# Two transfers between the tenth and the eleventh of 24 in a decoder layer's attention stage

## The chip, the cores and the metric

The kernel runs on one core of a Trainium2 chip. The metric is the device time of one execution in microseconds (us). A core has a matrix engine (TensorE, PE in the profile; its weight loads are PEld), three engines for elementwise work (VectorE or DVE, ScalarE or ACT, GpSimd or POOL), an engine SP that issues DMA transfers here, and 16 DMA engines that carry them out. The engines run their own instruction streams and wait for one another by semaphores.

## The reference

A decoder layer over x of shape 16 x 256 x 512, in float32:

```python
x = x + attention(layernorm(x), q, k, v, o)          # 16 heads of 32, causal, 256 tokens
x = x + xattn(ctx, ctx, layernorm(x), ssm_kernel, D) # 32 groups of 8 channels
x = x + ffn(layernorm(x), w_gate_up, w_down)         # weights and activations rounded to 8-bit steps
```

The middle part multiplies context channels in pairs (kv[i,j] = k[i] * v[j] within a group), convolves each product along the sequence with the group's kernel, adds D times the product, and contracts with x. Here k and v are the same context, so of the 64 pairs of a group 36 differ. These pair products depend on the context alone, and the kernel makes them during the attention stage.

## The kernel before

The kernel has an attention stage (about the first 660 us), a short stage that prepares the feed-forward weights, and a stage for the convolution and the feed-forward part. The change lies in the attention stage.

The attention stage runs in 16 rounds, one for each of the 16 sequences. In round i, step s of 16 works on head s: scores on PE, mask and row maximum on DVE (`maxima`), exponential on ACT (`exps`), transpose of the probabilities on PE (`turn`, two heads behind), their split into a high and a low float16 half (`prob_high` on ACT into pT_hi, `prob_low` on DVE into pT_lo), and the product with the values on PE (`values`, three heads behind, so that the last three heads of a round are finished in the first steps of the next). Beside this the steps carry jobs for the neighbouring sequences: the projections QK of sequence i+1 in steps 0 to 7, V in steps 8 to 11, transposes (X, A) and the output projection (O) of sequence i-1 up to step 15. The table ROUND holds this order, and each engine's `body` walks through it.

The scores of sequence i+1 need its projections in another layout: for each of four head rows of a tile three pieces of q and three of k (high and low halves) lie one below the other, so that one matmul of 96 rows sums three products. Moving them across partitions is done by DMA, 24 transfers of 64 KB on SP (`stack`, L266 to L273). They start when DVE has finished the low halves of the last QK job, in step 8 (semaphore g_free), and PE waits for all 24 in front of the next round's first score (semaphore stacked, at the top of PE's `body`).

The pair products of the context are made in four parts k = 0 to 3 in each round: SP loads context rows into c_in[k % 2] (`load_ctx`), POOL multiplies (`pairs`, L388 and L390, semaphore kv_made), ACT takes the high half into kv_s[k % 2] (`pairs_high`, L639, in steps 8, 12, 15 and, for k = 3, step 3 of the next round), POOL takes the low half into the same buffer (`pairs_low`, L395, semaphore kv_low), and SP stores both (`store_pairs`, L294). There are two buffers of each kind. So `load_ctx(i, 3)` waits for POOL's products of part 1, and `store_pairs(i, 0)` for POOL's low half of part 0; `pairs_high` of part 2, in step 15, waits until the store of part 0 has landed:

```python
act.wait_ge(kv_made, i * 4 + k + 1)
reached(act, kv_stored[k % 2], 16 * (i * 2 + k // 2))
nc.scalar.copy(kv_s[k % 2][:, 0], kv_f[k % 2][:]).then_inc(kv_high, 1)
```

POOL's order in a round is: pairs 0, low half 3 of the round before, value bias, `norm` of x two sequences ahead (it waits for DVE's statistics, which DVE takes in step 8, behind the last QK job), pairs 1, low half 0, value bias, pairs 2, low half 1, value bias, pairs 3, low half 2.

SP issues one transfer after the other in the order of its `body`; a wait in front of one holds all behind it. DMA issues stand in the profile as SPq.

Of the kernel before, what the change touches and what calls it, by code (L numbers as in the profile page):

```python
# [52 lines left out]
def reached(eng, sem, value):  # L53

    if not isinstance(value, int) or value > 0:
        eng.wait_ge(sem, value)  # L56
# [11 lines left out]
def alone(eng, sem):  # L68


    eng.wait_ge(sem, 1)
# [17 lines left out]
def round_jobs(i):  # L89

    return [j for j in ROUND if not isinstance(i, int) or 0 <= i + j[2] < B and (i, j[0]) != (0, "V")]


def count_before(i, size):

    if isinstance(i, int):
        return size(JOBS0) + sum(size(round_jobs(k)) for k in range(i))
    return i * size(ROUND) + (count_before(LOOP0, size) - LOOP0 * size(ROUND))


def jobs_before(i):
    return count_before(i, len)
# [33 lines left out]
def attention(nc, ctx, x, wqT, wkT, wvT, woT, bq, bk, bv, bo, w1, eye, mask, x1d, eye_f, eye_b, w_raw,  # L136
# [67 lines left out]
    started = sem("started")  # L204
# [12 lines left out]
    g_free = sem("g_free")  # L217
# [20 lines left out]
    has = lambda jobs, name: any(j[0] == name for j in jobs)  # L238
# [5 lines left out]
    def stack_parts(p):  # L244

        for j in range(HPT):
            rows = slice(HD * j, HD * j + HD)
            for r, (q, k) in enumerate(((q_hi, k_hi), (q_hi, k_lo), (q_lo, k_hi))):
                yield q_st[p][HD * r:HD * r + HD, j], q[rows]
                yield k_st[p][HD * r:HD * r + HD, j], k[rows]  # L250

    with nc.Block() as block:
        @block.sync
        def _(sp):
            def load(i):

                alone(sp, started)
                reached(sp, xn_done, i * TT)
                sp.dma_start(x_in[:], x[bass.ds(i, 1)].rearrange("a (t p) d -> p (a t) d", p=P)).then_inc(x_loaded, 16)

            def load_weights(n, w):

                reached(sp, w_split, n - 1)
                sp.dma_start(raw[n], w.rearrange("(t p) o -> p t o", p=P)).then_inc(w_in[n], 16)

            def stack(i, p, before):  # L266


                alone(sp, started)
                sp.wait_ge(g_free, before)  # L270
                for dst, src in stack_parts(p):
                    sp.dma_start(dst, src).then_inc(stacked, 16)

            def residual(i):
                sp.dma_start(x_res[:], x[bass.ds(i, 1)].rearrange("a (t p) d -> p (a t) d", p=P)).then_inc(res_loaded, 16)

            def store(i, done):

                alone(sp, started)
                sp.wait_ge(g_free, done)  # L280
                sp.dma_start(x1d[bass.ds(i, 1)].rearrange("a (t p) d -> p (a t) d", p=P), x_out[:]).then_inc(x_stored, 16)

            def load_ctx(i, k):

                alone(sp, started)
                reached(sp, kv_made, i * 4 + k - 1)
                sp.dma_start(c_in[k % 2][:], ctxr[bass.ds(i * 2 + k // 2, 1), :, PM * (k % 2):PM * (k % 2) + PM, :]
                             .rearrange("h p m c -> p (h m) c")).then_inc(ctx_in[k % 2], 16)

            def store_pairs(i, k):  # L290

                alone(sp, started)
                sp.wait_ge(kv_low, i * 4 + k + 1)
                sp.dma_start(kvd[bass.ds(i * 4 + k, 1)].rearrange("q p c -> p (q c)"),  # L294
                             kv_s[k % 2][:].rearrange("p a m c -> p (a m c)")).then_inc(kv_stored[k % 2], 16)

            sp.sem_inc(started, 1)
            load(0)
            load_weights(0, wqT)
            load_weights(1, wkT)  # L300
            load(1)
            load_weights(2, wvT)
            load_weights(3, woT)

            sp.dma_start(tap_f[:, 0:D], kerpad[:, 0, :]).then_inc(taps_in, 16)
            sp.dma_start(tap_f[:, D:D + P - 1], kerpad[:, P - 1, D - P + 1:D]).then_inc(taps_in, 16)
            sp.dma_start(tap_d[:], dvec.rearrange("a h -> h a"), allow_slow_non_contiguous=True).then_inc(taps_in, 16)
            load_ctx(0, 0)
            load_ctx(0, 1)
            stack(0, 0, 1 + max(n for n, j in enumerate(JOBS0) if j[0] == "QK"))  # L310

            def body(i, p):
                jobs = round_jobs(i)
                first, last = isinstance(i, int) and i == 0, isinstance(i, int) and i == B - 1
                if has(jobs, "X"):
                    load(i + 2)
                if not first:
                    load_ctx(i, 1)
                    store_pairs(i - 1, 2)
                load_ctx(i, 2)  # L320
                if not first:
                    store_pairs(i - 1, 3)
                if has(jobs, "QK"):
                    k = 1 + max(n for n, j in enumerate(jobs) if j[0] == "QK")
                    stack(i + 1, 1 - p, jobs_before(i) + k)
                load_ctx(i, 3)
                store_pairs(i, 0)
                if not last:
                    load_ctx(i + 1, 0)
                store_pairs(i, 1)  # L330
                if has(jobs, "O"):

                    store(i - 1, jobs_before(i) + len(jobs))
                residual(i)

            sp.wait_ge(taps_low, 1)
            sp.dma_start(tapd, tap_s[:]).then_inc(taps_stored, 16)
            for i in range(LOOP0):
                body(i, i % 2)

            sp.wait_ge(w_split, 4)
            for g in range(2):
                sp.dma_start(w_raw[g][:], w1[g * DT * P:(g + 1) * DT * P].rearrange("(t p) d -> p t d", p=P)).then_inc(ahead_in, 16)
            with sp.Fori(LOOP0, LOOP1 - 1, 2) as i:
                body(i, 0)
                body(i + 1, 1)
            for i in range(LOOP1, B):
                body(i, i % 2)
            store_pairs(B - 1, 2)
            store_pairs(B - 1, 3)  # L350
            store(B - 1, jobs_before(B) + len(JOBS_END))
            sp.wait_ge(taps_stored, 16)
            for p in range(2):
                sp.wait_ge(kv_stored[p], 16 * NQ // 2)
            sp.wait_ge(x_stored, 16 * B)
            sp.wait_ge(ahead_in, 32)
# [1283 lines left out]
```

## Time and profile before

| | |
|---|---|
| median of 3 runs | 1298.21 us (1296.14 to 1298.54) |
| profiled execution | 1299.82 us, span 1298.0 us |
| PE busy | 1148.5 us, 88% of the span |
| DVE, ACT, POOL busy | 1002.2, 881.2, 953.9 us |
| mean granted clock of PE | 0.952 of full speed |
| largest DMA groups | stores of products 64 x 576 KB; stack 384 x 64 KB; context rows 64 x 192 KB |

Busy shares are means over stages with different limits. For a change inside one stage the rows of that stage matter: which engine is busy there, and what it waited for last.

### The profile page before, as it was taken

How to read it: one execution, taken by the hardware profiler on the slowest of the kernel's cores; microseconds unless marked ns; L12 is line 12 of the kernel's file. 1: busy time of each engine (PE TensorE's matmuls, PEld its weight loads, DVE VectorE, ACT ScalarE, POOL GpSimd, SP SyncE). 2: the span in 40 equal slices, each digit the busy share in tenths (PEclk: the TensorE clock that was granted, in tenths of full speed). 3: DMA queues.
4: the chain of work that ended last, by engine and by line, in shares of the span. 5: the costliest groups of instructions: out<-in, count | busy, mean ns of one | idle time of the engine just before them, and what ended most of it. 6: DMA issues, size and time to landing. Idle time of an engine off the chain costs nothing. (4 is left out here: it accounts for less than half of the span.)

```text
span 1298.0 us, 33415 instructions
## 1 busy us (share of the span) xinstructions
PE 1148.5 (88%) x10020; PEld 816.5 (63%) x10082; DVE 1002.2 (77%) x3160; ACT 881.2 (68%) x1821; POOL 953.9 (73%) x1048
## 2 busy tenths in 40 slices
PE   4779999999999999999766799999999999999985
PEld 3566776766767776677534566666666666666652
DVE  4467877777787777787659588898888888888972
ACT  4477877777787777778737266666667666666654
POOL 1157766766776676767743699999999999999972
PEclk9879999999999999999675899999999999999996
DMA  6244655555445555444455434444444444344400
GB/s 197 74 154 122 208 180 175 174 184 157 138 159 177 177 175 185 157 136 144 164 195 181 125 123 130 134 137 137 137 137 128 126 118 127 130 131 135 130 26 25
DMA packets 87840, 186.57 MB, mean 144 GB/s; under 512 B 12176, under 2 KB 28816, under 8 KB 87760
## 3 DMA queue, kind: packets, MB, share of 16 engines
q1 hardware_dynamic: 86896, 185.02, 44.7%
q10 hardware_dynamic: 864, 0.66, 0.2%
q8 instruction: 28, 0.46, 0.2%
q14 instruction: 52, 0.43, 0.1%
HBM read 105.86 MB, written 54.61 MB: 124 GB/s over the span
## 5 line engine op out<-in xcount | busy, mean ns | idle before, releaser
L625 ACT ACTIVATE prob<-masked,negmax 128x128 f32<-128x128 f32 (+1 forms) x512 | 206.4, 454 | 68.1 <-DVE negmax L754 66.5
L754 DVE CUSTOM_DVE_ANT_0 masked<-s_ps,mask_f 128x128 f32<-128x128 f32 (+1 forms) x512 | 161.1, 351 | 34.7 <-issue 27.7
L997 PE MATMUL y_ps<-kv,toep 128*128 128x288 f16 x640 | 184.8, 289 | 1.4 <-DVE prod L1333 1.4
L998 PE MATMUL y_ps<-kv,toep 128*128 128x288 f16 x640 | 184.4, 288 | 0.0
L999 PE MATMUL y_ps<-kv,toep 128*128 128x288 f16 x640 | 184.3, 288 | 0.0
L388 POOL TENSOR_TENSOR kv_f<-c_in 128x1024 f32<-128x1024 f32 x64 | 143.8, 2247 | 38.8 <-DMA c_in<-in_ctxr 38.8
L760 DVE TENSOR_TENSOR pT_lo<-t_ps,pT_hi 128x384 f16<-128x384 f32 x256 | 140.8, 550 | 40.5 <-ACT pT_hi L633 40.3
L1053 PE MATMUL f_ps<-w1T,xiT 128*128 128x512 bf16 (+1 forms) x736 | 168.5, 364 | 2.7 <-ACT xiT L1174 0.9
L1232 POOL TENSOR_TENSOR tree<-prod 128x512 f32<-128x512 f32 x128 | 163.1, 1274 | 1.3 <-DVE prod L1333 1.3
L1181 ACT ACTIVATE silu<-gate,sx 128x512 f32<-128x512 f32 (+1 forms) x96 | 66.0, 688 | 139.8 <-DVE gate L1387 139.8
L395 POOL TENSOR_TENSOR kv_s<-kv_f,kv_s 128x1152 f16<-128x1152 f32 x64 | 152.2, 2379 | 4.2 <-ACT kv_s L639 3.9
L633 ACT CAST pT_hi<-t_ps 128x384 f16<-128x384 f32 x256 | 122.2, 478 | 22.5 <-PE t_ps L519 22.1
L519 PE MATMUL t_ps<-eye_f,prob 128*128 128x128 f32 x768 | 131.9, 281 | 0.0
L1254 POOL TENSOR_TENSOR hid<-silu,up 128x512 f32<-128x512 f32 (+1 forms) x96 | 113.5, 1183 | 16.9 <-DVE up L1393 9.8
L1053 PEld LDWEIGHTS f_ps<-w1T,xiT 128*128 128x128 bf16 x768 | 75.3, 99 | 70.3 <-issue 2.5
L1321 DVE TENSOR_TENSOR prod<-y_ps,qT 128x512 f32<-128x512 f32 x128 | 87.3, 682 | 39.9 <-PE y_ps L999 37.9
L534 PE MATMUL o_ps<-v_hi,pT_hi 128*128 128x33 f16 x768 | 86.3, 180 | 35.9 <-DVE pT_lo L760 31.3
L534 PEld LDWEIGHTS o_ps<-v_hi,pT_hi 128*128 128x128 f16 x768 | 67.5, 97 | 67.6 <-DVE pT_lo L760 49.1
L639 ACT CAST kv_s<-kv_f 128x1152 f16<-128x1152 f32 x64 | 73.3, 1145 | 54.1 <-DMA kv_pairs<-kv_s 53.8
L379 POOL TENSOR_TENSOR att<-att,bv_b 128x256 f32<-128x256 f32 x64 | 46.6, 728 | 85.4 <-DVE att L771 85.4
L510 PE MATMUL s_ps<-k_st,q_st 96*128 96x128 f16 (+1 forms) x512 | 86.5, 251 | 18.8 <-DMA k_st<-k_hi 18.8
L1234 POOL TENSOR_TENSOR tree<-tree 128x256 f32<-128x256 f32 x128 | 93.4, 730 | 10.0
(156 smaller groups left out, 3532.6 us busy)
## 6 DMA issues: line engine op xcount, KB each, us to landing
kv_pairs<-kv_s SPq DMA_DIRECT2D x64, 576.0 KB, 3.9
kv<-kv_pairs SPq DMA_DIRECT2D x32, 1152.0 KB, 8.0
c_in<-in_ctxr SPq DMA_DIRECT2D x64, 192.0 KB, 3.5
x_in<-in_x SPq DMA_DIRECT2D x16, 512.0 KB, 6.5
q_st<-q_hi SPq DMA_DIRECT2D x128, 64.0 KB, 2.0
k_st<-k_hi SPq DMA_DIRECT2D x128, 64.0 KB, 2.0
x_res<-in_x SPq DMA_DIRECT2D x16, 512.0 KB, 6.8
x_after_attention<-x_out SPq DMA_DIRECT2D x16, 512.0 KB, 5.4
```

What stands on the lines that cost most here:

```text
L388: nc.gpsimd.tensor_tensor(f[:, :, 0:4 * w].rearrange("p m (d c) -> p m d c", d=4), c[:, :, None, 0:w].broadcast_to([P, PM, 4, w]), shifted ...
L395: nc.gpsimd.tensor_tensor(kv_s[k % 2][:, 1], kv_f[k % 2][:], kv_s[k % 2][:, 0], ALU.subtract).then_inc(kv_low, 1)
L519: mm = nc.tensor.transpose(t_ps[h % 2][:, c * P:(c + 1) * P], prob[h % 2][:, c * P:(c + 1) * P], eye_f[:])
L534: nc.tensor.matmul(dst, ph, v_hi[p][:, kt, h, 0:VW], start=kt == 0, stop=False)
L625: ins = nc.scalar.activation(prob[h % 2][:, at:at + w], masked[h % 2][:, at:at + w], ACT.Exp, bias=negmax[:, h % 2, t:t + 1], scale=-1.0)
L754: ins = nc.vector.tensor_tensor_reduce(masked[h % 2][:, at:at + w], s_ps[h % 2][:, at:at + w], mask_f[:, S - w:S], -1.0, FAR, ALU.add, ALU ...
L760: nc.vector.tensor_tensor(pT_lo[h % 2][:], t_ps[h % 2][:, 0:PCOL], pT_hi[h % 2][:], ALU.subtract).then_inc(plo_done, 1)
L997: nc.tensor.matmul(dst, toep[p][:, 0, taps], c[:, 0, m], start=mt == 0, stop=False)
L998: nc.tensor.matmul(dst, toep[p][:, 0, taps], c[:, 1, m], start=False, stop=False)
L999: mm = nc.tensor.matmul(dst, toep[p][:, 1, taps], c[:, 0, m], start=False, stop=mt == lt)
L1053: mm = nc.tensor.matmul(f_ps[side][:, 0:w], xiT[:, t, :], w1T[:, t, side * I_FF + at:side * I_FF + at + w], start=t == 0, stop=t == DT - 1)
L1232: nc.gpsimd.tensor_tensor(tree4[:], pr[:, :, 0:4 * w], pr[:, :, 4 * w:8 * w], ALU.add).then_inc(t4_done, 1)
```

## The change

In each round that has a next sequence, the load of context rows of part 3 and the store of the products of part 0 are issued between the tenth and the eleventh stack transfer, with their waits; before, they followed the 24th. The 24 transfers, their order among themselves, and all other engines' instructions are the same.

```diff
-            def stack(i, p, before):
-
-
-                alone(sp, started)
-                sp.wait_ge(g_free, before)
-                for dst, src in stack_parts(p):
+            def stack(i, p, before, n0=0, n1=24):
+
+                if n0 == 0:
+                    alone(sp, started)
+                    sp.wait_ge(g_free, before)
+                for dst, src in list(stack_parts(p))[n0:n1]:
                     sp.dma_start(dst, src).then_inc(stacked, 16)
...
-                    stack(i + 1, 1 - p, jobs_before(i) + k)
+                    stack(i + 1, 1 - p, jobs_before(i) + k, 0, 10)
                 load_ctx(i, 3)
                 store_pairs(i, 0)
+                if has(jobs, "QK"):
+                    stack(i + 1, 1 - p, jobs_before(i) + k, 10, 24)
                 if not last:
                     load_ctx(i + 1, 0)
                 store_pairs(i, 1)
```

On SP before, in the loop's second round, from the ninth of the 24 transfers to the store behind them (q_st0 and k_st0 are the stack, c_in1 the context rows, kv_s0 the products):

```order
L272 DMA q_st0<-q_hi 32x1024
L272 DMA k_st0<-k_lo 32x1024
L272 DMA q_st0<-q_lo 32x1024
L272 DMA k_st0<-k_hi 32x1024
...
L272 DMA k_st0<-k_hi 32x1024
L56 REGISTER_ALU [waits started]
L287 ISA [waits kv_made]
L287 DMA c_in1<-in_ctxr 128x384
L294 ISA [waits kv_low,started]
L294 DMA kv_pairs<-kv_s0 128x2304
```

The same place on SP after, from the ninth transfer to the twelfth:

```order
L272 DMA q_st0<-q_hi 32x1024
L272 DMA k_st0<-k_lo 32x1024
L56 REGISTER_ALU [waits started]
L287 ISA [waits kv_made]
L287 DMA c_in1<-in_ctxr 128x384
L294 ISA [waits kv_low,started]
L294 DMA kv_pairs<-kv_s0 128x2304
L272 DMA q_st0<-q_lo 32x1024
L272 DMA k_st0<-k_hi 32x1024
```

The load and the store, with the waits for kv_made and kv_low, moved from behind the 24th transfer to behind the tenth, so 14 transfers now stand behind both waits.

## Rows read from the trace of the kernel before

**Rows 1.** Busy time by stage: busy us of each engine (count), PEclk, DMA share, GB/s
```profile
340.00:380.00 40.00, 36.61 (x393) 27.41 (x392) 31.06 (x121) 31.04 (x73) 28.11 (x25) 1.00 0.51 163
```

**Rows 2.** Waits of ACT and of PE, 85 to 620 us: total, times, longest
```profile
ACT kv_s L639 <- DMA kv_pairs<-kv_s: 48.1, 14, 4.9
...
PE o_ps L534 <- DVE pT_lo L760: 22.6, 37, 1.7
```

**Rows 3.** Timeline of SP, one round: start us, duration, what it issues
```profile
375.65 0.55 SPq L272 DMA_DIRECT2D q_st<-q_hi  x1
...
381.31 0.59 SPq L272 DMA_DIRECT2D k_st<-k_lo  x1
381.95 0.59 SPq L272 DMA_DIRECT2D q_st<-q_lo  x1
...
390.18 0.59 SPq L272 DMA_DIRECT2D k_st<-k_hi  x1
391.05 0.35 SPq L287 DMA_DIRECT2D c_in<-in_ctxr  x1
391.63 0.36 SPq L294 DMA_DIRECT2D kv_pairs<-kv_s  x1
...
413.56 0.53 SPq L272 DMA_DIRECT2D q_st<-q_hi  x1
```

**Rows 4.** Timeline of PE, same round: in brackets the idle before, and its releaser
```profile
392.35 0.34 PE L510 MATMUL s_ps<-k_st,q_st 96*128 96x128 f16 x2 [0.30 <-DMA k_st<-k_hi]
...
397.78 0.19 PE L534 MATMUL o_ps<-v_hi,pT_hi 128*128 128x33 f16 x1 [1.42 <-DVE pT_lo L760]
```

**Rows 5.** Timeline of ACT, same round
```profile
395.60 1.15 ACT L639 CAST kv_s<-kv_f 128x1152 f16<-128x1152 f32 x1 [3.42 <-DMA kv_pairs<-kv_s]
```

**Rows 6.** First scores of rounds 1 and 14; stack and low halves in round 14
```profile
87.45 0.50 PE L510 MATMUL s_ps<-k_st,q_st 96*128 96x128 f16 x2 [2.86 <-DMA k_st<-k_hi]
...
581.58 0.34 PE L510 MATMUL s_ps<-k_st,q_st 96*128 96x128 f16 x2 [0.18 <-DMA k_st<-k_hi]
...
602.33 0.52 SPq L272 DMA_DIRECT2D q_st<-q_hi  x1
603.52 2.38 POOL L395 TENSOR_TENSOR kv_s<-kv_f,kv_s 128x1152 f16<-128x1152 f32 x1 [0.87 <-ACT kv_s L639]
```

**Rows 7.** Timeline of POOL, the round of rows 3
```profile
377.71 0.19 POOL L367 TENSOR_TENSOR var_e<-mv,eps 128x2 f32<-128x2 f32 x1 [4.31 <-DVE mv L742]
...
381.74 2.38 POOL L395 TENSOR_TENSOR kv_s<-kv_f,kv_s 128x1152 f16<-128x1152 f32 x1
```

**Rows 8.** Another round, the third: PE's scores, the next stack's start, busy time and PEclk by us
```profile
164.93 0.34 PE L510 MATMUL s_ps<-k_st,q_st 96*128 96x128 f16 x2 [1.82 <-DMA k_st<-k_hi]
...
170.57 0.33 PE L510 MATMUL s_ps<-k_st,q_st 96*128 96x128 f16 x2
...
172.60 0.33 PE L510 MATMUL s_ps<-k_st,q_st 96*128 96x128 f16 x2
...
185.38 0.55 SPq L272 DMA_DIRECT2D q_st<-q_hi  x1
...
166.00:167.00 1.00, 1.00 (x6) 0.73 (x5) 0.04 (x2) 0.00 (x0) 1.00 (x1) 0.50 0.79 209
...
169.00:170.00 1.00, 1.00 (x11) 0.90 (x10) 1.00 (x4) 1.00 (x3) 1.00 (x1) 1.00 1.06 363
```

**Rows 9.** Other idle times of PE, and the granted clock behind them
```profile
619.83 0.50 PE L510 MATMUL s_ps<-k_st,q_st 96*128 96x128 f16 x2 [2.98 <-DMA k_st<-k_hi]
620.00:621.00 1.00, 1.00 (x12) 0.94 (x11) 0.54 (x3) 0.00 (x0) 0.00 (x0) 0.50 0.98 383
...
624.84 0.21 PE L534 MATMUL o_ps<-v_hi,pT_hi 128*128 128x33 f16 x1 [2.65 <-DVE pT_lo L760]
...
511.45 0.19 PE L534 MATMUL o_ps<-v_hi,pT_hi 128*128 128x33 f16 x1 [1.65 <-DVE pT_lo L760]
512.00:514.00 2.00, 2.00 (x28) 1.85 (x27) 1.53 (x7) 2.00 (x7) 0.46 (x1) 1.00 0.92 326
```

## The prediction

> **What bounds the kernel now.** I read the busy time by stage first, then the waits of the attention stage, then one round on SP, PE, ACT and POOL in order of time. The change touches only the attention stage, some 16 rounds up to about 660 us of a span of 1298.0. In a steady stretch PE is busy 36.61 of 40 us at granted clock 1.00, with DVE and ACT near 31 and POOL at 28 [rows 1]. The reader is to see there that PE sets the pace of a round, and that little of its idle time is left to win.
>
> Between 85 and 620 us the longest wait of ACT that is not an exchange with DVE or PE is for the store of products: 48.1 us in 14 waits. PE waits 22.6 us for pT_lo [rows 2], much of it behind that wait of ACT, as the round below shows.
>
> One round shows how these hang together. SP starts the 24 stack transfers at 375.65, 0.63 apart; the last starts at 390.18, and PE's first score, which waits for all 24, starts at 392.35 [rows 3, 4]. So from the stack's start to the round's first score (call it S) it is 16.70 us, and 2.17 of that follow the last issue. PE idled only 0.30 before that score: the stack lands just as PE gets through its other work. The store of products goes out behind the stack at 391.63 [rows 3]; ACT, which must overwrite that buffer, stands 3.42 us until 395.60 [rows 5]. PE goes on meanwhile with scores and projections, and only later stands 1.42 us for pT_lo, at 397.78 [rows 4]. So ACT's 3.42 cost PE 1.42. From the first score to the next round's stack (call it X) it is 413.56 - 392.35 = 21.21 [rows 3, 4]; the last such stretch before the tail has 602.33 - 581.58 = 20.75 [rows 6]. The rounds lie near these two; I take 21.0. Fourteen first scores lie between 87.45 and 581.58 [rows 6], a period of 494.13 / 13 = 38.0.
>
> **The change part by part.** Nothing is added or removed. Per round two issues, the load of context rows and the store of products, move ahead of 14 stack transfers, and their two waits with them.
>
> *What SP now waits for.* Ten transfers are issued by 381.95 [rows 3]. The load waits for products that POOL finished before it began the low halves at 381.74 [rows 7], so it doesn't wait. The store waits for these low halves themselves, and they end at 381.74 + 2.38 = 384.12 [rows 7]. They cannot come sooner: POOL stood 4.31 us for DVE's statistics until 377.71 [rows 7], and DVE computes these only after the same last projection that lets the stack start. So the wait is tied to the stack's start, 8.47 us behind it, and moves with it. An SP that has waited needs up to 0.28 to go on (from the end of the last transfer, 390.18 + 0.59, to the load at 391.05), and one issue with its registers and semaphores takes about 0.58, as from the load at 391.05 to the store at 391.63 [rows 3]. The eleventh transfer so starts between 384.12 + 0.36 = 384.5 and 384.12 + 0.28 + 0.58 = 385.0, not at 381.95: 2.5 to 3.0 us late. I take 2.8, nearer the upper end, since the load and the store of the rows also pay their registers. Behind the waiting store stand the 14 transfers, then the next load and store, the attention output, the residual and the next x: PE waits for the first of these; the others go out as late as the round's first score does, and shift with it.
>
> *What the late stack costs.* The last transfer lands 2.8 us later, so S becomes 19.5. By then PE has nothing else: its 0.30 of cover is used up, and its wait grows to about 3.1 us a round. The traffic that goes in front (768 KB) has left before the last transfer: the store at 391.63 let ACT go 3.97 us later [rows 3, 5], and the last transfer now goes out some 8.8 us behind it.
>
> *What the early store gives.* Issued at about 384.4, it has landed by about 388.4; ACT gets to that buffer at about 392.2 (395.60 - 3.42 [rows 5]) and so stands no more. But PE gains only what it lost: the 1.42 here. The earlier context rows give POOL some 2.6 us, and nobody waits for POOL there.
>
> *What the longer idle does to PE's clock.* Round 3 of before is the model, since its stack was late by itself. PE idled 1.82 us and started at 164.93 at full clock; from 166 to 167 the granted clock was 0.50 (1.2 of 2.4 GHz), and it was back after 169 [rows 8]. Its first two steps took 170.57 - 164.93 = 5.64, where a step at full clock takes 2.03 (170.57 to 172.60) [rows 8]: the drop cost 5.64 - 4.06 = 1.58. PE had no wait for pT_lo in that round, and X was 185.38 - 164.93 = 20.45 [rows 8]. At full clock it would have been 18.87. At the tail of the stage an idle of 2.98 us had the clock at 0.50 in the next us [rows 9]. An idle of 1.65 us at 511.45 left it at 1.00 [rows 9]. The new 3.1 lies on the side of 1.82 and 2.98, so I take a drop in every round: X = 20.45. Bounds: no drop, 18.87; two spans at 0.50 one behind the other, 20.45 + 1.58 = 22.0.
>
> The Trainium skill has a rule that speaks against such a change (TensorE: Matmul & The Clock Gate, section HAM oscillation — how this bites in real kernels): a kernel that waits for a DMA in front of each batch of matmuls can see PE's clock drop anew in every batch, and not once. By that rule all 14 rounds pay, as in my sum; without it the sum would be that of the first rival. The trace of before agrees only in part, since its 1.82 us dropped the clock and its 1.65 us did not.
>
> *Sum.* Fourteen first scores (rounds 1 to 14) come 2.8 later each: +39.2. X falls from 21.0 to 20.45 in 12 of these rounds, and stays in the two that had a drop before, the first (its score at 87.45 took 0.50 where others take 0.34 [rows 6]) and the third: -6.6. Round 15 differs: its products are ready early (POOL's low halves run at 603.52 to 605.9, before the tenth transfer is out at 602.33 + 6.3 = 608.6 [rows 6]), so there the stack is only longer by two issues, 2 x 0.58 = 1.16, and PE's wait of 2.65 at 624.84 goes [rows 9]: -1.5. Together +31.1 on the profiled execution's 1299.8, that is 1331. The median shown, 1298.2, is 1.6 below that execution, so I forecast 1329.
>
> **The rivals.** *The clock holds* (slower, but little). If 3.1 us of idle doesn't drop it, or drops it in few rounds, a round costs 2.8 - (21.0 - 18.87) = +0.7; 14 of these less 1.5 are +8, so 1306 on the median's scale. For it: the 1.65 that did nothing. Against: 1.82 and 2.98 did.
>
> *The clock stays down longer* (slower still). With X = 22.0 a round costs +3.8, the sum is +52, so 1350; half of the rounds give 1340. For it: at the tail a long idle was followed by 0.50 too [rows 9], and the new idle is longer than that of round 3. Against: round 3, as full of work as the others, had it back soon.
>
> *The freed ACT decides* (faster). If the products were ready when the tenth transfer is out, SP would not stop, the stack would be only 1.16 longer, PE would idle about 1.5 and the clock would mostly hold: a round gives 1.16 - 2.13 = -0.97, and 14 with the tail -15, so 1283. It decides where the stack's delay is under 2.1 us; that needs low halves at or before 383.3 (381.95 + 2.1 less the 0.7 taken above from their end to the eleventh transfer), and they end at 384.12. For it: only that round 15 is such a case. Against: POOL stood waiting for DVE, and can't start sooner [rows 7].
>
> *No change to be measured.* It needs the delay to fall on 2.1 with no drop, or the stack's tail to be hidden; PE's 0.30 of cover [rows 4] says it isn't.
>
> **How the numbers follow.** Forecast (a drop in nearly every round) 0.68; clock holds 0.15; clock down longer 0.09; freed ACT decides 0.05; no change 0.03. The time is the forecast's, 1329. The range goes down to 1306, the centre of the second case, and up to 1341, about half of the third: 1306 to 1341. A difference under 0.2% (2.6 us) can't be told from none here. Faster 0.05, same 0.03, slower 0.92.
>
> **What would show it.** On SP an idle of about 1.5 to 2 us in front of the store, ended by POOL's low halves, and the eleventh transfer about 9 us behind the first. On PE a wait of about 3 us for the stack in each round, the clock at 0.50 in the us behind it, and no wait for pT_lo at the fourteenth head's values. ACT's wait for the store gone. A period of about 40 us where it was 38.0. I am wrong if the tenth and eleventh transfers lie less than 2 us apart (beyond their own spacing and the two issues), or if PE's wait for the stack grows by much less than SP's delay.

## The result and the profile after

The changed kernel takes 1323.0 us (median of 4 runs, 1320.87 to 1323.15) against 1298.38 for the kernel before (4 runs, 1296.14 to 1298.87): a ratio of 1.0189, 95% interval 1.0176 to 1.0201, so 24.6 us slower. The forecast was 1329, range 1306 to 1341. The profiled span went from 1298.0 to 1321.1.

SP's timeline, one round of the changed kernel (start us, duration, what it issues), answers [rows 3]:

```profile
391.36 0.55 SPq L272 DMA_DIRECT2D q_st<-q_hi  x1
...
397.02 0.59 SPq L272 DMA_DIRECT2D k_st<-k_lo  x1
397.88 0.35 SPq L287 DMA_DIRECT2D c_in<-in_ctxr  x1
400.04 0.36 SPq L294 DMA_DIRECT2D kv_pairs<-kv_s  x1
400.46 0.52 SPq L272 DMA_DIRECT2D q_st<-q_lo  x1
...
409.10 0.59 SPq L272 DMA_DIRECT2D k_st<-k_hi  x1
```

The load goes out 0.27 behind the tenth transfer; the store then stands until 400.04. POOL's timeline says for what (answers [rows 7]):

```profile
393.42 0.20 POOL L369 TENSOR_TENSOR var_e<-mv,eps 128x2 f32<-128x2 f32 x1 [4.30 <-DVE mv L744]
...
397.45 2.38 POOL L397 TENSOR_TENSOR kv_s<-kv_f,kv_s 128x1152 f16<-128x1152 f32 x1
```

The low halves end at 399.83, 8.47 behind the stack's start as before, and the eleventh transfer starts 9.10 behind it, not 6.30. PE's timeline at the first score of this round and of an earlier one, and SP's start of the stack in each (answers [rows 4] and the last row of [rows 3]):

```profile
332.53 0.34 PE L512 MATMUL s_ps<-k_st,q_st 96*128 96x128 f16 x2 [3.26 <-DMA k_st<-k_hi]
...
411.24 0.34 PE L512 MATMUL s_ps<-k_st,q_st 96*128 96x128 f16 x2 [3.49 <-DMA k_st<-k_hi]
```
```profile
351.29 0.54 SPq L272 DMA_DIRECT2D q_st<-q_hi  x1
...
431.57 0.53 SPq L272 DMA_DIRECT2D q_st<-q_hi  x1
```

PE now stands 3.49 for the stack where it stood 0.30. S (stack start to first score) is 411.24 - 391.36 = 19.88. X (first score to the next stack) is 351.29 - 332.53 = 18.76 in the one round and 431.57 - 411.24 = 20.33 in the other. What divides them is the clock, in the busy time by stage (PEclk is the third figure from the end):

```profile
334.00:335.00 1.00, 1.00 (x19) 0.95 (x18) 0.37 (x1) 0.48 (x2) 0.00 (x0) 1.00 1.02 387
```
```profile
411.00:412.00 1.00, 0.77 (x8) 0.73 (x9) 0.29 (x3) 0.00 (x0) 1.00 (x1) 1.00 0.94 340
...
413.00:414.00 1.00, 1.00 (x15) 0.80 (x14) 0.08 (x1) 0.19 (x1) 0.00 (x0) 0.50 1.04 329
414.00:415.00 1.00, 1.00 (x8) 0.90 (x6) 0.49 (x3) 0.00 (x0) 0.00 (x0) 0.50 0.95 193
...
416.00:417.00 1.00, 1.00 (x19) 0.93 (x17) 0.20 (x1) 0.37 (x2) 0.00 (x0) 1.00 1.07 350
```

Of the 14 rounds, ten have such a stretch at 0.50, and four have none. In these four X is 18.76 or 18.77; in nine of the ten it is 20.33 to 20.55; in the tenth of the fourteen it is 21.53, and there the clock was at 0.50 from before the first score (451.21) until 456.

ACT's timeline at the place where it stood 3.42 before (answers [rows 5]), and the waits of ACT from 85 to 645 us:

```profile
407.79 1.14 ACT L641 CAST kv_s<-kv_f 128x1152 f16<-128x1152 f32 x1
412.01 0.48 ACT L635 CAST pT_hi<-t_ps 128x384 f16<-128x384 f32 x1 [3.08 <-PE t_ps L521]
```
```profile
ACT pT_hi L635 <- PE t_ps L521: 98.8, 57, 5.0
ACT prob L627 <- DVE negmax L756: 41.2, 71, 1.0
```

The row at 407.79 has no idle time in front of it any more, and the 48.1 us of wait for the store [rows 2] are gone. In their place ACT waits for PE's transposes, which stand behind the late stack: ACT now waits for the stack together with PE.

The shift of the stage, in the two profiles: first score of round 14 at 609.46, +27.9 on [rows 6]; first score of round 15 at 648.24, +28.4 on [rows 9]; last transposes of the attention on PE at 681.70 against 658.00, +23.7; span +23.1. The last round gives 4.7 back; why is told below. Changed kernel, then before:

```profile
681.70 1.56 PE L477 MATMUL g_ps<-eye_f,att 128*128 128x128 f32 x8 [2.27 <-POOL att L381]
```
```profile
658.00 1.94 PE L475 MATMUL g_ps<-eye_f,att 128*128 128x128 f32 x8 [2.27 <-POOL att L379]
```

### The profile page after: what moved, and what is told of

The parts are those of the page before. It is cut to its first block and busy times, and to the rows that moved or that the text cites. A ratio compares the mean times of both kernels' runs of the same rounds, so it can differ in the third digit from the quotient of the medians.

```text
span 1321.1 us, 33415 instructions
## 1 busy us (share of the span) xinstructions
PE 1151.8 (87%) x10020; PEld 825.6 (62%) x10082; DVE 1007.4 (76%) x3160; ACT 885.4 (67%) x1821; POOL 952.6 (72%) x1048
## 5 line engine op out<-in xcount | busy, mean ns | idle before, releaser
L521 PEld LDWEIGHTS t_ps<-eye_f,prob 128*128 128x128 f32 x768 | 97.5, 147 | 0.1
```

Of the source, the lines that this page charges most:

```text
L521: mm = nc.tensor.transpose(t_ps[h % 2][:, c * P:(c + 1) * P], prob[h % 2][:, c * P:(c + 1) * P], eye_f[:])
```

## The experiments

Seven variants, each timed beside the kernel before. Line numbers in their rows are their own.

**load_only: only the load between.** From the changed kernel:

```diff
                     stack(i + 1, 1 - p, jobs_before(i) + k, 0, 10)
                 load_ctx(i, 3)
-                store_pairs(i, 0)
                 if has(jobs, "QK"):
                     stack(i + 1, 1 - p, jobs_before(i) + k, 10, 24)
+                store_pairs(i, 0)
```

> Only the load of context rows stands between the tenth and the eleventh stack transfer; the store of products stands behind the 24th as in before. Theory (SP standing for POOL's low halves makes the stack late): the load has nothing to wait for, so the eleventh transfer is late by one issue, 0.6 to 0.9 us, and PE's wait for the stack grows from 0.3 to about 1.0. The store is issued no later than before, so ACT stands for it as before (about 3.4) and PE's later wait for pT_lo shrinks by what the first wait grew: no change, 1298 (1295 to 1302), clock at full speed. Rival (the traffic put in front delays the transfers): 192 of the 768 KB are in front, so about a quarter of the measured +24.6: 1304. Rival (two more issues on SP in front of the 14): half of it: 1310.

Measured: 1296.44 against 1296.42, ratio 1.0001 (0.9986 to 1.0017). SP's timeline, and ACT's wait for the store from 85 to 620 us:

```profile
381.41 0.59 SPq L272 DMA_DIRECT2D k_st<-k_lo  x1
382.27 0.35 SPq L287 DMA_DIRECT2D c_in<-in_ctxr  x1
382.68 0.51 SPq L272 DMA_DIRECT2D q_st<-q_lo  x1
```
```profile
ACT kv_s L641 <- DMA kv_pairs<-kv_s: 46.9, 14, 5.1
```

The eleventh transfer starts 1.27 behind the tenth, that is 0.64 late, and nothing is lost: PE's longer wait for the stack (0.8 to 1.7 in the later rounds) stands inside the time that ACT's wait for the store takes anyway. The load's place is not the cause, and here a stack 0.6 late was free, with ACT standing behind it.

**store_only: only the store between.** The same edit with load and store exchanged.

> Only the store of products stands between the tenth and the eleventh transfer; the load of context rows stands behind the 24th. Theory (the wait of the store): nearly the whole cost stays, since the wait for the low halves ends at the same 8.5 us behind the stack's start: S (stack start to first score) 19.4 to 19.7 us, period 39.5 to 40, 1318 to 1324. POOL waits again some 2.6 us a round for its context rows, and nobody waits for POOL. Rival (traffic): three quarters, 1317. Rival (issues): half, 1310.

Measured: 1326.5, ratio 1.0217 (1.0172 to 1.0263). S is 19.6 to 20.3 from the second round on, much as in the changed kernel. The cost is all with the store and its wait. The time lies a little above the 1318 to 1324 that were expected: the profile has the clock at 0.50 in eleven of the 14 rounds, and in three of these X is 21.3 to 21.5.

**wait_alone: the store's wait without the store.** SP waits for the low halves between the tenth and the eleventh transfer, but load and store stay behind the 24th:

```diff
                     stack(i + 1, 1 - p, jobs_before(i) + k, 0, 10)
+                    alone(sp, started)
+                    sp.wait_ge(kv_low, i * 4 + 1)
+                    stack(i + 1, 1 - p, jobs_before(i) + k, 10, 24)
                 load_ctx(i, 3)
                 store_pairs(i, 0)
-                if has(jobs, "QK"):
-                    stack(i + 1, 1 - p, jobs_before(i) + k, 10, 24)
```

> The wait alone: between the tenth and the eleventh transfer SP waits for POOL's low halves, but load and store stay behind the 24th as in before. Theory (standing SP makes the stack late): S is 16.7 + 2.2 to 2.5 = about 19.1, PE idles 2.6 to 2.8 for the stack in each round, the clock drops in most rounds; the store goes out later by the same time, so ACT's stand for it (about 3.4) comes back and X is 20.5 to 21.2: 1320 to 1332, as slow as the change or slower. Rival (traffic or issues in front): neither is there, so 1298.

Measured: 1324.7, ratio 1.0207 (1.0181 to 1.0234). SP, the round's first score on PE, and ACT's longest wait:

```profile
397.01 0.59 SPq L272 DMA_DIRECT2D k_st<-k_lo  x1
399.89 0.51 SPq L272 DMA_DIRECT2D q_st<-q_lo  x1
```
```profile
410.21 0.34 PE L513 MATMUL s_ps<-k_st,q_st 96*128 96x128 f16 x2 [2.48 <-DMA k_st<-k_hi]
```
```profile
ACT kv_s L642 <- DMA kv_pairs<-kv_s: 75.3, 14, 7.2
```

No byte has moved in front of the 14 transfers, and the loss is as large as in the changed kernel. So the standing SP alone is enough for it; traffic in front isn't needed. That the two times are equal is a sum, though. In the changed kernel the two issues and a slow transfer behind the store add to the delay (the eleventh transfer starts 9.10 behind the stack's start there and 8.54 here; S is 19.85 on the mean of rounds 2 to 14 there and 19.07 here), and its early store gives as much back. The rows show that too. Here the eleventh transfer is only 2.25 late (S 18.86 in this round), but ACT's wait is back and larger, and X is 20.5 to 20.8 in rounds at full clock, where the changed kernel has 18.8. In rounds with the drop X is much the same in both (20.45 to 20.95 here, 20.3 to 20.55 there, but for one round in each): there PE, at half its clock, has little or no wait for pT_lo left, so the drop hides the time that ACT stands.

**busy_pe: the clock taken out.** The changed kernel, with PE kept at work in front of its wait:

```diff
+                if not first:
+                    for _ in range(20):
+                        nc.tensor.transpose(s_ps[0][:, PCOL:512], eye_f[:], eye_f[:])
                 pe.wait_ge(stacked, (i + 1) * (24 * 16))
```

> The changed kernel, and in each round but the first 20 transposes more on PE (128 x 128, of the unit matrix, into columns of a scores bank that nothing reads) in front of its wait for the stack, about 2.2 us of PE work inside an idle of 3.2. Theory (the clock is part of the cost): the granted clock stays at 1.00 in the first us of every round, X is 18.8 in all rounds where ten of fourteen had 20.4 or more, so 1323 less about 10 x 1.68 + 1.1 = 1305 (1303 to 1309). S and the wait of SP stay. Rival (the drop of the clock costs nothing, since ACT and DVE set the pace there): 1323.

Measured: 1310.9, ratio 1.0116 (1.0090 to 1.0142); span 1307.0. The first score of a round on PE, and busy time in the us behind it:

```profile
443.52 0.34 PE L512 MATMUL s_ps<-k_st,q_st 96*128 96x128 f16 x2 [1.00 <-DMA k_st<-k_hi]
```
```profile
444.00:445.00 1.00, 1.00 (x11) 0.90 (x10) 0.83 (x5) 0.70 (x3) 0.81 (x1) 1.00 1.08 431
445.00:446.00 1.00, 1.00 (x19) 0.95 (x18) 0.37 (x1) 0.48 (x2) 0.00 (x0) 1.00 0.99 395
```

S is still 19.6 to 20.3, but from the third round on the clock stays at 1.00 and X is 18.75 to 18.89 in all twelve. By the ratios 0.73 of the 1.89% lost were the clock, some 10 to 12 us, with no other work taken away. It stays 6 us above what was expected, just outside the 1303 to 1309: the first two rounds still had the drop (X 21.56 and 20.43), and early rounds had S up to 21.0.

**both_16: the same two behind the sixteenth transfer.** The changed kernel with 16 in place of 10.

> Load and store as in the change, but between the sixteenth and the seventeenth transfer. Theory (the wait): sixteen transfers are out 10.1 us behind the stack's start, the low halves are ready at 8.5, so SP does not stand; the stack is late by two issues, 1.2 to 1.5 us; the store lands in front of ACT's need, so ACT does not stand; X is 18.8 in rounds without a drop of PE's clock and 20.4 with one. PE idles about 1.6 us, at the edge of what dropped the clock. Without drops the period is about 36.8 where it was 38.0: 1280; with drops in half of the rounds 1291. Rival (traffic in front of the last transfers): even less time for 768 KB to drain in front of the last eight, so at least as slow as the change, 1320 or more.

Measured: 1295.4, ratio 0.9978 (0.9954 to 1.0002): no gain that can be told from none. SP and the first score:

```profile
422.88 0.59 SPq L272 DMA_DIRECT2D k_st<-k_lo  x1
423.74 0.36 SPq L287 DMA_DIRECT2D c_in<-in_ctxr  x1
424.33 0.36 SPq L294 DMA_DIRECT2D kv_pairs<-kv_s  x1
424.74 0.52 SPq L272 DMA_DIRECT2D q_st<-q_lo  x1
425.31 0.85 SPq L272 DMA_DIRECT2D k_st<-k_hi  x1
```
```profile
431.56 0.34 PE L512 MATMUL s_ps<-k_st,q_st 96*128 96x128 f16 x2 [1.76 <-DMA k_st<-k_hi]
```

SP doesn't stand, and 28 us of loss are gone with six transfers' difference in place. The time is still 4 us above the 1291 that went with drops in half of the rounds, though only five idles of PE, of 1.87 to 4.31 us, dropped the clock in the 14 rounds of the profile. S is 18.15 here (1.45 late, of which 0.26 is the slow issue behind the store) and 18.42 on the mean of rounds 2 to 14, 1.46 late, where 1.2 to 1.5 were expected; X is 19.41 on the mean, 1.62 less than before. So the two nearly cancel.

**store_16: only the store, behind the sixteenth.** As store_only, with 16 in place of 10.

> The store of products alone between the sixteenth and the seventeenth transfer, the load of context rows behind the 24th. Theory: SP does not stand (low halves ready at 8.5 us, sixteen transfers out at 10.1), the stack is late by one issue, S 17.3 to 17.5; PE idles about 1.0, less than any idle that dropped the clock, so X is 18.8 in all rounds from the fourth on; period about 36.2 where it was 38.0: 1272 (1268 to 1280). Rival (the store's traffic between the transfers delays their landing): S 18 or more, no gain, 1295.

Measured: 1289.0, ratio 0.9923 (0.9900 to 0.9946): 0.8% faster, some 10 us, where 26 were expected; outside the 1268 to 1280, and not the rival's 1295 either. SP at the store, and the transfers after it:

```profile
382.67 0.37 SPq L294 DMA_DIRECT2D kv_pairs<-kv_s  x1
383.09 0.51 SPq L272 DMA_DIRECT2D q_st<-q_lo  x1
383.65 0.84 SPq L272 DMA_DIRECT2D k_st<-k_hi  x1
...
387.71 0.59 SPq L272 DMA_DIRECT2D k_st<-k_hi  x1
```

In this round S is 17.93 (expected 17.4): the second issue behind the store takes 0.84 where the others take 0.59, and the first score (390.28) starts 2.57 behind the last issue, not 2.17. From the fifth round on, S is like this, 17.9 to 18.3 with X 18.8, in every other round; in the rounds between, S is about 17.5, but X is 19.5 to 20.6 in four of the five, with PE waiting 0.2 to 1.3 for pT_lo. So part of what a shorter S gives is lost again in X; what sets that was not tried. The clock did not drop from the third round on, as expected, though PE idled 1.1 to 2.9 and not 1.0.

**act_store: the store on ACT's queue.** The kernel before, without `store_pairs(i, 0)` on SP, and on ACT, behind step 13's other work:

```diff
+                    if s == 13:
+                        act.wait_ge(kv_low, i * 4 + 1)
+                        act.dma_start(kvd[bass.ds(i * 4, 1)].rearrange("q p c -> p (q c)"),
+                                      kv_s[0][:].rearrange("p a m c -> p (a m c)")).then_inc(kv_stored[0], 16)
```

> The kernel before, with the store of part 0 of the products issued by ACT in step 13 (it waits for the low halves, long done by then) and no more by SP; the load stays behind the 24th transfer. Theory: the stack is as early as before (S 16.7, PE idle 0.3 to 0.5), ACT does not stand in step 15, X is 18.8: period 35.5 where it was 38.0, so -2.3 to -2.5 a round, 1298 less 32 to 35 = 1265 (1262 to 1272). ACT pays some 0.4 to 0.6 us of issue a round, beside PE. Rival (ACT's wait cost PE only 1.4 a round): 1298 - 14 x 1.4 = 1278; rival (ACT is held by its issue as long as by the wait): 1298.

Measured: 1287.7, ratio 0.9922 (0.9905 to 0.9938): level with store_16, 35 us under the changed kernel, and 23 us above what was expected. ACT's issue, SP's issues beside it, and the round's first score:

```profile
380.67 0.34 ACTq L687 DMA_DIRECT2D kv_pairs<-kv_s  x1
```
```profile
380.89 0.59 SPq L272 DMA_DIRECT2D k_st<-k_hi  x1
381.52 1.28 SPq L272 DMA_DIRECT2D q_st<-q_hi  x1
```
```profile
388.03 0.34 PE L509 MATMUL s_ps<-k_st,q_st 96*128 96x128 f16 x2 [1.48 <-DMA k_st<-k_hi]
```

ACT has no idle time at its issue: its next cast starts at 380.70. But S is 17.4 to 18.0 from the fourth round on, not 16.7, though nothing stands between the transfers on SP: one issue beside the store takes 1.28, and in every other round the first score starts 2.6 to 2.7 behind the last issue. X is 19.45 on the mean, not 18.8; it is 19.4 to 20.9 in four of the rounds with the shorter S. Against before that is +0.8 by S and -1.6 by X a round. The rivals (1278 and 1298) are missed as well.

## Why the prediction was right

**SP's wait.** Right, in place and size: 9.10 from the stack's start to the eleventh transfer, where 8.85 to 9.35 follow from the working; POOL's wait for DVE's statistics, 4.30 us, stands in front of it as before. wait_alone shows it as the cause.

**The late stack.** Right. S is 19.85 on the mean over rounds 2 to 14, 16.96 before: 2.89 late, taken as 2.8. (The last transfer's distance from the store, given as 8.8, is 8.6 by the working's own figures; it was 9.06.)

**What the early store gives.** The price in the sum was right, the words and the way to it were not. With the clock held, X is 18.8, against the 18.87 worked out from round 3. But the working says that PE gains only its wait of 1.42, and X fell from 21.21 in that round [rows 3, 4] to 18.76: 2.4, nearer to the 2.13 that the sum goes by (21.0 less 18.87). And round 3 would not have had 18.87 at full clock, for ACT stood for the store there too (ACT's timeline, before):

```profile
167.44 1.15 ACT L639 CAST kv_s<-kv_f 128x1152 f16<-128x1152 f32 x1 [4.19 <-DMA kv_pairs<-kv_s]
```

Rounds 2 and 4 of before, beside it, with ACT standing about as long and no drop, have X 20.77 and 20.80. So in round 3 the drop and ACT's wait lay over each other, and X was 20.45, no longer than in those two. What 20.45 less 1.58 gives is the length of this stretch by PE's own work. busy_pe confirms that X has this length when ACT doesn't stand. The working had no row of such a round, so here its 18.87 was lucky.

**The clock.** The mechanism was right, its frequency too high. "I take a drop in every round" is the term that was mis-sized: ten of 14 had it in the profile. X fell by 0.99 a round on the mean (21.03 to 20.04) where 0.47 were in the sum, 7.3 us less loss over 14 rounds. Where the drop came, X was 20.33 to 20.55 in nine rounds, 20.45 as taken from round 3. The rival "the clock holds" describes the other four rounds, and busy_pe comes near its sum: 1310.9 with two drops left, where 1306 were worked out.

The rule of the Trainium skill that was weighed (TensorE: Matmul & The Clock Gate, section HAM oscillation — how this bites in real kernels) is borne out by the changed kernel in ten rounds of 14, not in all, though each has the same kind of DMA wait.

**The tail.** Too small: -1.5 in the sum. The profiles have the first score of round 15 at +28.4 and the last transposes at +23.7, so the stretch between fell from 38.17 to 33.46. The busy time by stage, changed kernel and then before, shows a difference in the clock:

```profile
652.00:654.00 2.00, 1.02 (x23) 0.82 (x19) 1.93 (x11) 1.42 (x4) 0.43 (x1) 1.00 0.80 202
...
660.00:662.00 2.00, 2.00 (x18) 1.96 (x19) 1.59 (x10) 1.39 (x4) 2.00 (x3) 0.50 0.17 31
```
```profile
638.00:640.00 2.00, 2.00 (x19) 1.83 (x17) 1.43 (x5) 2.00 (x6) 2.00 (x3) 0.51 0.19 76
```

Four us behind the last round's first score (648.24) the clock was back at 1.00, though it fell once more from 658 to 665; before, it was still at 0.51 some 19 us behind it (619.83 [rows 9]). The wait of 2.65 that ACT's store cost there [rows 9] is gone too; a later one for pT_lo grew from 0.72 to 1.46. The variants sort this in part. store_only, both_16 and act_store have an early store and the clock at 0.50 for some 16 to 17 us behind that score, and the same stretch takes 33.9 in each; load_only and wait_alone have a late store and the clock at 0.50 from 2 to 19 us behind it, and it takes 35.8 and 36.5. So the early store is worth about 1.9 to 2.6 of the 4.7, and the changed kernel's shorter time at 0.50 little beside that (33.5 against 33.9). The rest of the 4.7 is open.

**The sum.** Forecast +31.1 on the profile; measured +23.1: -7.3 by X, -2.3 by round 15 and the tail, +1.2 by S, +1.0 by a later start of round 1's stack, -0.6 in the later stages. The last two lie where nothing was changed. The two largest errors have the same sign, and the forecast came out high.

**The rival of the freed ACT.** It named the point from which it decides: a delay of the stack under 2.1 us, with no standing SP. both_16 is that case, with a delay of 1.46, and came out at 1295, not 1283: S grew by more than the 1.16 of two issues, and drops remained in five rounds. In store_16, with one of the two issues, the gain is clear (1289), so the price was right in sign.

## What to carry to other kernels

On an in-order queue a transfer is not only its own issue: a wait in front of it is charged to everything behind, so ask when its data are ready, counted from the same event that lets the rest start. Here the store alone, six places later or on another engine's queue, turned 25 us of loss into 10 of gain. When a wait goes, count what the engine that sets the pace lost by it (2.4 of 3.4 us here, by its whole stretch X and not by its largest idle of 1.4 alone), not what the waiting engine lost; and if that engine is PE, price the drop of its clock with the new idle.

## What the runs showed of the hardware

The length of PE's idle did not decide alone whether its clock dropped. It dropped behind idles of 1.82 (before), 1.87 and 1.91 (both_16), and held behind 2.88 (store_16), 3.26 and 3.53 (changed kernel). What divides them is left open here. Where ACT didn't stand, a drop cost a round some 1.6 to 1.8 us (20.33 to 20.55 against 18.77), and 2.6 to 2.8 in four rounds of the changed kernel and of store_only whose clock was down from before the first score until 5.5 to 5.7 us behind it. Where ACT stood for the store, a drop made X no longer (before: 20.45 with one, 20.77 and 20.80 in the rounds beside it without).

An issue on SP is slower beside a store of 576 KB: 0.81 to 0.87 in most rounds, up to 1.22, for the second transfer behind it on the same queue, and 1.28 to 1.32 from the fifth round on with the store on ACT's queue; most others take 0.59. From the fifth round on, the first score started 2.56 to 2.90 behind the last issue of the stack in every other round of store_16 and act_store, and 2.09 to 2.19 in the rounds between; load_only has 2.74 to 2.98 in six rounds, with its store behind the 24th transfer. Why, and why X alternates in the first two at full clock (18.8 and 19.4 to 20.9), was not tried.
